# A rounded-part subtraction on TensorE, moved from 64 rows to all 128 rows

### What does this kernel compute?

```python
def reference(x, txt, ...):
    h = _L0_tok_ref(x, L0_tok_W, L0_tok_b, L0_tok_class_token, L0_tok_pos_embed)
    h = jnp.concatenate([h, txt], axis=1)                      # 64 x 229 x 192
    h = h + _L0_attn_ref(_layernorm(h, axis=-1), L0_attn_Wq, L0_attn_Wk, L0_attn_Wv, L0_attn_Wg, L0_attn_Wo, ...)
    h = h + _L0_ffn_ref(_layernorm(h, axis=-1), L0_ffn_gate_w, L0_ffn_gate_b, L0_ffn_W1, L0_ffn_B1, ...)
    return h
...
    # in _L0_ffn_ref
    xt = x.reshape(-1, D)
    w, idx = gate(xt, gate_w, gate_b)                          # top 2 of 8 experts
    combine = jnp.einsum('tk,tke->te', w, jax.nn.one_hot(idx, E, dtype=w.dtype))
    per_expert = expert_ffn(xt, W1, B1, W3, B3, W2, B2)
    routed = jnp.einsum('ted,te->td', per_expert, combine)
    out = routed + shared_ffn(xt, Ws1, Bs1, Ws3, Bs3, Ws2, Bs2)
```

### What does the change do?

The subtraction of the last 64 features takes all 128 rows of the copy that stands beside zeros, and the 64 columns of the identity that pick the rounded rows; the output is 64 partitions of the bank instead of 128. The ones in `x2B_z` are set at the start, as `low_2` now reads them (against zeros of the identity).

```diff
-        SET_TOK = 6
-        SET_ATTN = 9
-        SET_ALL = 16
+        SET_TOK = 8
+        SET_ATTN = 11
+        SET_ALL = 18
...
             for rows in (x1B_z[DB:P, :], x1Z_b[0:DB, :], x2B_z[0:DB, :], wZ[0:DB, :]):
                 nc.vector.memset(rows.bitcast(U32), 0).then_inc(s_set, 1)
+            dve.wait_ge(s_set, SET_ZERO)
+            for row in (0, LO_ROW):
+                nc.vector.memset(x2B_z[row:row + 1, :].bitcast(U32), ONE_BITS).then_inc(s_set, 1)
...
                 for row in (0, LO_ROW):
-                    for rows in (xtZ[row:row + 1, :], x2B_z[row:row + 1, :]):
-                        last = nc.vector.memset(rows.bitcast(U32), ONE_BITS)
-                    last.then_inc(s_set, 1)
+                    nc.vector.memset(xtZ[row:row + 1, :].bitcast(U32), ONE_BITS).then_inc(s_set, 1)
...
-            def less_hi(bankA, bankB, xA_hi, xB, s_hi, done, copies, s_low):
+            def less_hi(bankA, bankB, xA_hi, xB, rows, s_hi, done, copies, s_low):
...
                 pe.wait_ge(s_hi, done + copies)
-                nc.tensor.matmul(bankB, ident[0:DB, :], xB, start=False, stop=True, skip_group_check=True).then_inc(s_low, 1)
+                nc.tensor.matmul(bankB[0:DB, :], ident[:, rows], xB, start=False, stop=True, skip_group_check=True).then_inc(s_low, 1)
 
             def low_1(p):
-                less_hi(psA[:, 2, 0:TT], psA[:, 3, 0:TT], x1A_hi[:, :], x1B[0:DB, :], s_x1hi, X1_HI * p, X1_HI, s_x1low)
+                less_hi(psA[:, 2, 0:TT], psA[:, 3, 0:TT], x1A_hi[:, :], x1B_z[:, :], slice(0, DB), s_x1hi, X1_HI * p, X1_HI, s_x1low)
 
             def low_2(p):
-                less_hi(psF[:, 2, 0:TT], psF[:, 3, 0:TT], x2A_hi[:, :], x2B[0:DB, :], s_x2hi, 3 * p, 3, s_x2low)
+                less_hi(psF[:, 2, 0:TT], psF[:, 3, 0:TT], x2A_hi[:, :], x2B_z[:, :], slice(DB, P), s_x2hi, 3 * p, 3, s_x2low)
 
             def x_low(p, a):
                 n = len(round_tiles(p, a)) * P
-                less_hi(psF[:, 2, 0:n], psF[:, 3, 0:n], xtA_hi[:, 0:n], xtB[0:DB, 0:n], s_xhi,
+                less_hi(psF[:, 2, 0:n], psF[:, 3, 0:n], xtA_hi[:, 0:n], xtZ[:, 0:n], slice(DB, P), s_xhi,
                         3 * (rounds_done(p, a) - 1), 3, s_xlow)
```

### Where does the old version spend its time?

The page is one execution under the profiler, slowest core; times in us unless marked ns, Lnnn a source line. Parts: engine busy times, 40 slices in busy tenths (PEclk is TensorE's granted clock), DMA queues, the critical chain, the costliest instruction groups (busy, mean ns, idle before and its releaser), DMA issues. The chain is left out here.

```text
span 2635.2 us, 50884 instructions
## 1 busy us (share of the span) xinstructions
PE 2280.0 (87%) x12896; PEld 1972.9 (75%) x12896; DVE 1583.6 (60%) x4994; ACT 1590.3 (60%) x3899; POOL 1312.4 (50%) x1155
## 2 busy tenths in 40 slices
PE   2789998989999898998999899998999999987574
PEld 1678787877788787877788788777888777876363
DVE  3556676666676666666666666666666667664221
ACT  3446666666666666666666666666666666664232
POOL 0344556555555555555555555655555555553233
PEclk6899999999999999999999999999999999998566
DMA  5401222222222222222212222222212222221222
GB/s 138 110 28 49 55 51 51 58 57 55 41 48 54 54 51 50 56 57 57 52 36 57 53 52 49 54 58 57 55 38 50 54 54 47 52 40 40 59 45 29
DMA packets 162217, 141.64 MB, mean 54 GB/s; under 512 B 20756, under 2 KB 155349, under 8 KB 162166
## 3 DMA queue, kind: packets, MB, share of 16 engines
q1 hardware_dynamic: 114310, 89.95, 12.7%
q0 software_dynamic: 47856, 51.08, 11.3%
HBM read 78.66 MB, written 66.01 MB: 55 GB/s over the span
## 5 line engine op out<-in xcount | busy, mean ns | idle before, releaser
L797 POOL TENSOR_TENSOR swap<-swap,rot_tab 128x458 f32<-128x458 f32 x384 | 453.4, 1229 | 232.8 <-ACT swap L921 225.5
L830 POOL DMA_INDIRECT slots<-x2row,index x254 | 252.0, 992 | 612.3 <-DVE heads L1378 481.5
L841 POOL DMA_INDIRECT out<-hb,tile_id x217 | 359.7, 1657 | 231.2 <-ACT hb L1049 102.9
L1165 DVE TENSOR_TENSOR qk<-psA,rot_tab 128x458 f32<-128x458 f32 x384 | 242.6, 632 | 214.6 <-ACT swap L921 207.9
L1172 DVE TENSOR_TENSOR qk<-qk,swap 128x458 f32<-128x458 f32 x384 | 275.8, 731 | 63.2 <-POOL swap L797 61.8
L920 ACT ACTIVATE swap<-psA 64x458 f32<-64x458 f32 x384 | 211.3, 550 | 137.4 <-DVE qk L1172 110.0
L1516 PE MATMUL psF<-w_tok,patch 128*128 128x192 f32 (+1 forms) x1536 | 256.3, 327 | 2.6 <-DMA patch<-in_patches 2.6
L1710 PE MATMUL psF<-w,gT 97*128 (+1 forms) x746 | 186.1, 372 | 78.4 <-ACT gT L1042 44.9
L1516 PEld LDWEIGHTS psF<-w_tok,patch 128*128 128x128 f32 (+1 forms) x1536 | 251.3, 177 | 3.0 <-DMA patch<-in_patches 2.9
L1480 PE MATMUL psA<-x1A_hi,wA_hi 128*128 128x458 f32 x480 | 205.6, 428 | 41.0 <-DMA w_o<-in_w_o 30.5
L1028 ACT ACTIVATE hb<-psF 128x384 f32<-128x384 f32 x202 | 94.2, 466 | 232.8 <-PE psF L1504 204.7
(11 more groups left out here) (241 smaller groups left out, 6050.0 us busy)
## 6 DMA issues: line engine op xcount, KB each, us to landing
patch<-in_patches SPq DMA_DIRECT2D x32, 1176.0 KB, 6.5
xt<-slots SPq DMA_DIRECT2D x245, 100.5 KB, 2.4
out<-hid SPq DMA_DIRECT2D x64, 96.0 KB
out<-hid SPq DMA_DIRECT2D x64, 75.8 KB
slots<-x2row,index POOLq DMA_INDIRECT x254, 2.5
slots<-in_c_fill SPq DMA_DIRECT2D x36, 100.5 KB, 2.5
out<-hb,tile_id POOLq DMA_INDIRECT x217, 3.6
hid<-in_txt SPq DMA_DIRECT2D x64, 24.0 KB
```

Source lines behind the costliest of these rows:

```text
L797: nc.gpsimd.tensor_tensor(s, s, rot_tab[:, k:k + 1, :].to_broadcast([P, 2, T]), ALU.mult).then_inc(s_sin, 1)
L830: nc.gpsimd.indirect_dma_start(slots, bass.IndirectOffsetOnAxis(ap=index[:, slot, c:c + 1], axis=0), x2row[:, c, :], None).then_inc(s_scat ...
L841: nc.gpsimd.indirect_dma_start(out_rows, bass.IndirectOffsetOnAxis(ap=tokens_of[:, j:j + 1], axis=0), hb[:, buffer_of(p, g), j % 2, :], No ...
L1165: nc.vector.tensor_tensor(qk[:, n, :].rearrange("p (b t) -> p b t", b=2), psA[:, n % 4, 0:TT].rearrange("p (b t) -> p b t", b=2), rot_tab[ ...
```

### How long did it take before?

| what | value |
|---|---|
| time, median of 3 runs | 2632.53 us (2621.45 to 2636.01) |
| the profiled execution | 2637.39 us, span 2635.2 us, granted TensorE clock 0.942 |
| TensorE matmul busy | 2280.0 us, 87% |
| TensorE weight load busy | 1972.9 us, 75% (overlaps matmuls) |
| ScalarE busy | 1590.3 us, 60% |
| VectorE busy | 1583.6 us, 60% |
| GpSimd busy | 1312.4 us, 50% |

### Faster or slower?

About level: a run takes 0.46% less time than it did.

The changed kernel takes 2618.86 us (median of 12 runs, 2612.4 to 2627.28), the kernel before on the same chip 2632.41 us (12 runs, 2621.45 to 2637.97). The ratio is 0.9954 with a 95% interval of 0.9938 to 0.9970: 13.5 us, about half a per cent, faster.

The account below looks back on a forecast made before the run. The prediction took TensorE, busy 87% of the span, to bound the kernel. The first x_low's 4 us, the second's 14 and 1 for the flush summed to 19 us, giving 2613 us, 8 times in 10 between 2595 and 2631.

Parts of the forecast that it names:

- the 64 rows are dear: At L1535, beside full-row neighbours: 0.39 us to the next start, then 0.32, against 0.21 for equals; 128 rows should remove the excess.
- 64 output columns are not: 128 rows by 64 columns should cost nothing visible; the opposite case, the same drain as 64 rows, gives 2640 us (slower: 0.07).
- a drain when the number of rows changes: Reading of the excess around the 64-row matmul: about 0.4 us of TensorE per call, 0.1 ahead, 0.2 in it, 0.1 behind.
- the shared expert's matmul (`low_2`) brings nothing: At low_2: nothing of its 12 us comes through, as a 1.7 us wait for VectorE follows within 10 us.
- attention's matmul (`low_1`) brings nothing: The call for the attention side sits between waits for ScalarE, so its saving won't reach the end.
- The first routed matmul of the turn: First x_low: about 0.4 us, followed by a 0.7 us wait for ScalarE's copy; a third counted, 4 us.
- The second routed matmul: Second x_low: 0.37 us up to the next matmul plus about 0.1 around it; 0.45 us in 31 turns, 14 us.
- the flush: 1 us counted for the flush, within the 19 us sum.
- faster by over 0.5%: Outcome for the whole kernel given a chance of 0.60, against 0.33 for within 0.5% and 0.07 for slower.
- 50 us of possible gain: Upper limit for the whole kernel: about 0.4 us of TensorE per call, four calls a turn, 32 turns.

### Why the kernel became half a per cent faster, and what of the prediction held

The main cause: a matmul that uses 64 of the 128 rows, between matmuls that use all of them, costs TensorE about 0.4 us more than the same work over 128 rows where nothing else holds it up. A full turn has four such matmuls (133 in the whole execution), and the two of them that serve the routed experts carry the whole gain. With only these two changed the kernel took 2616.81 us beside 2630.58 us; with only the other two changed it took 2633.38 us. The full change took 2618.86 us beside 2632.41 us.

**That the 64 rows are dear, and that 64 output columns are not: right.** At the matmul for the shared expert (`low_2`) the prediction read 0.39 us and then 0.32 us between starts, where equals follow each other every 0.21 us, and expected both to fall to the common step. They did: 0.21 and 0.21 us. With 128 rows and all 128 columns the steps are 0.22 and 0.21 us and the kernel takes 2617.53 us beside 2630.58 us, so the row count alone does it. The prediction called the excess a drain when the number of rows changes. The rows show this much: in all 32 turns before, the weights for the 64-row matmul and those for the 128-row matmul behind it are loaded only when the matmul itself starts, 0.51 and 0.40 us behind the load ahead of each (medians); with 128 rows throughout a load starts every 0.21 us, a step ahead of its matmul. That the matmul behind pays too speaks for a cost of the change and not of the 64 rows as such. It isn't shown, as no run has two 64-row matmuls in a row. The page "TensorEngine Tiling (Array Packing)" of the Trainium skill, section Key Properties, says that changing the tiling mode drains the engine. The traces agree with that for the rows (0.18 us behind the matmul, 0.1 us on the steps ahead of it and one further) and show no such cost at this matmul between 128x128 and 128x64. That doesn't hold for every use of 64 columns: where attention runs two 128x64 products side by side, the step into the pair is 0.27 us, against 0.18 us between the products ahead of it, and why wasn't looked into:

```profile
1343.99 0.34 PE L1504 MATMUL psF<-wZ,x 128*128 x1
1344.26 0.41 PE L1600 MATMUL psA<-prob,val 128*64 128x229 f32 x1
```

**That the shared expert's matmul (`low_2`) brings nothing: right, but the wait that swallows it was another.** The prediction named the 1.7 us wait for VectorE ahead of the second `up` (an `up` is a group of first products of the experts), as VectorE's work hung on a busy ScalarE. In fact the 0.39 us were gone at the first `up` already: its wait for ScalarE's remainder copy of `x2B` grew from 5.7 us in 14 waits to 19.6 us in 32, against 32 times 0.39 = 12.5 us saved (the 5.7 us leave out waits under 0.15 us, so the growth looks a little larger than it is). ScalarE works through its table without a gap of note there, so an earlier matmul doesn't make its copy earlier. The copy starts 12.24 us into the turn before and 12.25 us after (before, then after; these turns begin at 1307.77 and 1074.36 us):

```profile
1320.01 0.55 ACT L1007 ACTIVATE x2B<-psF 64x458 fp32r<-64x458 f32 x1
```

```profile
1086.61 0.55 ACT L1007 ACTIVATE x2B<-psF 64x458 fp32r<-64x458 f32 x1
```

The 1.7 us wait doesn't come from ScalarE either but from a long integer addition on VectorE, as the last section shows. With that addition moved out of the way the wait is nearly gone (3.3 us in all, 31.8 before), and the row change is worth about the same as ever, 11.9 us: that wait had nothing left to swallow.

**That attention's matmul (`low_1`) brings nothing: right,** and for the reason given, that it sits between waits for ScalarE. TensorE is idle for 0.54 us ahead of it and for 0.62 us behind it, and with 128 rows the second wait is 0.67 us and the product behind it starts at the same time (a shift under 0.05 us). With `low_1` and `low_2` changed together and nothing else, the ratio was 1.0006 (interval 0.9994 to 1.0018).

**The first routed matmul of the turn was undersized.** The prediction let a third of 0.4 us through, because TensorE waits 0.7 us for ScalarE's copy of `gT` some 18 us later. Nearly all came through: the start behind the matmul is 0.36 us earlier, 0.31 us remain at the next `up`, and 0.28 us behind that wait, which stayed at 22.0 us in 35 times in both traces. It didn't swallow the saving because it hangs on TensorE itself, by a long way round: products of TensorE release an addition on VectorE, its result is stored, ScalarE's copy of `hid` waits 1.70 us for that store, and the copy of `gT` comes behind it.

```profile
1352.24 0.56 DVE L1441 TENSOR_TENSOR hid<-psF,hid 128x384 f32<-128x384 f32 x1 [0.41 <-PE psF L1710]
1358.45 0.84 ACT L907 ACTIVATE hid<-hid 128x768 f32<-128x768 f32 x1 [1.70 <-DMA out<-hid]
1359.20 0.36 ACT L1042 ACTIVATE gT<-psF 96x256 f32<-96x256 f32 x1
```

In the changed kernel the copy of `hid` starts 0.28 us earlier in the turn:

```profile
1124.76 0.84 ACT L907 ACTIVATE hid<-hid 128x768 f32<-128x768 f32 x1 [1.71 <-DMA out<-hid]
```

Up to the second routed matmul 0.27 us are left: 31 times 0.27 = 8.4 us, where 4 us were counted.

**The second routed matmul was oversized.** The prediction counted 0.45 us: 0.37 behind it, taken whole, and about 0.1 on the steps about it. But 0.37 us is the step, not the excess: 0.23 us of it remain with 128 rows. The step ahead (0.53 us before, 0.52 after) is unchanged too, as the matmul waits there for ScalarE's copy of its input. Net, this matmul brings 0.25 us (0.14 and 0.10 on the two steps behind), of which 0.07 go again within a microsecond; 0.18 us remain at the next `up`. That is 31 times 0.18 = 5.6 us, where 14 us were counted.

The two errors ran against each other: 8.4 and 5.6 make 14.0 us, beside a measured 13.5 us and a forecast of 19 us, of which 1 us stood for the flush and no run isolates it. So the forecast of 2613 us, 5.9 us too low and inside its range of 2595 to 2631 us, came that close in part by luck. The prediction held faster by over 0.5% for the likeliest outcome, with a chance of 0.60; the measured 0.46% falls just short of it, and the interval (0.30 to 0.62%) leaves that open.

**Where 50 us of possible gain went.** 32 turns times four calls at 0.4 us would be 51 us. `low_2` does save TensorE its 12.5 us, which go into the wait for ScalarE's copy. `low_1` has little to save, as TensorE is idle on both sides of it. At the second routed matmul 0.15 of the 0.4 us were never there, since a copy sets the step ahead of it. What is left at the end of a turn is 0.42 us, 31 times 0.42 = 13.0 us.

**The rival that the profiles suggested is out.** The two profiled spans differ by 22.4 us, and the trace after holds fewer turns with a long VectorE step. With that step moved in both kernels, so that no turn holds a long one, the row change was still worth 11.9 us (2613.06 beside 2624.95 us).

### What carries over to other kernels?

Compare the step from start to start with that of equal matmuls in the same trace, and charge a change only with the excess; a step of 0.37 us with a regular share of 0.23 us holds 0.14 us. If a copy with zeros exists anyway and the neighbours use all rows, run a short contraction over all rows too, where TensorE is the limit. Ask of every later wait whether its releaser hangs on TensorE, if need be through another engine or a store: then it moves along and takes nothing, and only a wait on an engine that runs without a gap for other reasons swallows the gain.

### What did the runs show of the hardware that was not expected?

A tiny VectorE instruction can cost a turn a microsecond. The addition on 128x4 integers took 3.13 us in 17 of 31 turns of the kernel before. In each of these turns it ends 0.04 us behind GpSimd's pair of 128x458 products (VectorE, then GpSimd; start us, us):

```profile
1322.28 3.13 DVE L1321 TENSOR_SCALAR x2row<-x2row 128x4 int32<-128x4 int32 x1
...
1325.87 0.54 DVE L1413 TENSOR_TENSOR hb<-psF,hb 128x384 f32<-128x384 f32 x1
```

```profile
1322.67 2.70 POOL L797 TENSOR_TENSOR swap<-swap,rot_tab 128x458 f32<-128x458 f32 x2
```

and in the next turn, where the first of the two products has begun 0.50 us ahead of it, it takes 0.87 us:

```profile
1397.23 0.87 DVE L1321 TENSOR_SCALAR x2row<-x2row 128x4 int32<-128x4 int32 x1
```

The product behind it (L1413) releases the second `up`, which waits 1.7 us in turns of the first kind; most of those turns last about 74.16 us, most of the others about 73.1 us. With the step behind that product it took 0.16 to 1.3 us, and the kernel 8.9 us less. "SBUF — State Buffer" of the Trainium skill, section Who interferes with whom, says that VectorE and GpSimd share a pair of ports as an exclusive lock, which goes for the whole instruction to whoever issues first, and that a `tensor_scalar` can take it when its operands meet certain conditions. The end at 1325.41 us, beside GpSimd's at 1325.37 us, agrees with such a lock. The order of the starts doesn't show it: the addition starts 0.39 us ahead of the pair by the rows, and waits through both products of it. No run here took the GpSimd work away, so the lock itself isn't shown.

The kinds of turns fit the gap between the profiled spans: six long additions fewer at about 1.1 us are 6.6 us, and 22.4 less 6.6 leaves 15.8 us, near the 13.5 us of the medians. This is rough: the trace after also holds four additions of 1.9 us, a length that the one before doesn't have. That they also make the spread of the runs of one kernel, some 16 us, is an inference, since only profiled executions show their turns.

A smaller thing shows too: of each saving at an `x_low`, 0.05 to 0.07 us are given back at the next routed `up`, whose second matmul starts 0.22 or 0.23 us behind the first in the changed kernel, where 0.18 us passed before. What takes it wasn't looked into.
